# The state space's convolution parted at token 127, and the kernel's head rearranged: x in two halves on two queues, bias rows in the later block

## What was changed

There are five parts. `x` is loaded in two halves, the second one from ScalarE's queue, each with a semaphore. The eight-expert bias rows (64 KB) are moved from the early block to the later one, and the matmul that reads them waits for that block. In the first mixture VectorE instead of ScalarE copies the second turned tile. In the state space the convolution and what follows it is parted at token 127 (127 and 129 tokens) instead of 128, and the first part no longer waits for the second normed tile. There is one filler matmul fewer ahead of the second mixture.

```diff
+CONV_PARTS = ((0, P - 1), (P - 1, TOK))
...
-EARLY_WIDTH = lay(EARLY, [("ident", P), ("bias1", Q * IT), ("bias2", Q), ("wr1", RH), ("br1", 1), ("wr2", E),
-                           ("bias2_rows", P)])
+EARLY_WIDTH = lay(EARLY, [("bias1", Q * IT), ("bias2", Q), ("wr1", RH), ("br1", 1), ("wr2", E), ("ident", P)])
...
-    ("D", 1), ("mu_k", 1), ("mu_r", 1), ("bias2_last_rows", P)])
+    ("D", 1), ("mu_k", 1), ("mu_r", 1), ("bias2_last_rows", P), ("bias2_rows", P)])
...
         @block.sync
         def _(sp):
-            sp.dma_start(x[:, :], x_in).then_inc(x_loaded, 16)
+            sp.dma_start(tile(x, 0), tile(x_in, 0)).then_inc(x_loaded[0], 16)
             sp.dma_start(early[:, :], early_in).then_inc(early_loaded, 16)
...
             def router(f):
-                for t in range(TILES):
+                for t in range(TILES if f else TILES - 1):
                     act.wait_ge(ln_T, TILES * LN_MIX[f] + t + 1)
                     act.activation(tile(xT, t), xh_T_act[t][:, 0:P], ACT.Copy).then_inc(xT_copied, 1)
...
-                for t in range(TILES):
+                for t, (lo, hi) in enumerate(CONV_PARTS):
                     act.wait_ge(a_z_mm, t + 1)
                     act.activation(tile(a_sz, t), a_zin[t][:, 0:P], ACT.Silu).then_inc(a_gate, 1)
                     act.wait_ge(a_conv_mm, t + 1)
-                    act.activation(tile(a_xact, t), a_conv[t][:, 0:P], ACT.Silu, bias=sp_("conv_b")).then_inc(a_act, 1)
+                    act.activation(a_xact[:, lo:hi], a_conv[t][:, 0:hi - lo], ACT.Silu, bias=sp_("conv_b")).then_inc(a_act, 1)
...
+            act.dma_start(tile(x, 1), tile(x_in, 1)).then_inc(x_loaded[1], 16)
             act.preload_act_table_set(SQRT)
...
-                        dve.wait_ge(x_loaded, 16)
+                        dve.wait_ge(x_loaded[t], 16)
...
+            def copy_second():
+
+                dve.wait_ge(ln_T, TILES)
+                dve.tensor_copy(tile(xT, 1), xh_T_act[1][:, 0:P]).then_inc(xT_copied, 1)
...
             def mixture_first():
                 norm(LN_MIX[0])
                 dve.wait_ge(early_loaded, 16)
+                copy_second()
                 router_hidden(0)
...
-                    dve.tensor_scalar(tile(a_relu, t), a_dt[t][:, 0:P], sp_("b_dt"), 0.0, ALU.add, ALU.max)\
+                    dve.tensor_scalar(a_relu[:, lo:hi], a_dt[t][:, 0:hi - lo], sp_("b_dt"), 0.0, ALU.add, ALU.max)\
...
                         pe.wait_ge(logits_read, 1)
+                        pe.wait_ge(side_loaded, 16)
                         for t in range(TILES):
-                            last = pe.matmul(tile(SF, t), tile(wT, t), ep("bias2_rows"), start=True, stop=True)
+                            last = pe.matmul(tile(SF, t), tile(wT, t), sp_("bias2_rows"), start=True, stop=True)
...
-                gate_input(0)
-                pe.wait_ge(a_xn, TILES)
-                for t, b in enumerate(a_conv):
+                for t, (lo, hi) in enumerate(CONV_PARTS):
+                    gate_input(t)
                     for n in range(3):
-                        last = pe.matmul(b[:, 0:P], conv_in[:, n, :], xn_pad[:, t * P + n:(t + 1) * P + n], start=n == 0,
-                                         stop=n == 2)
+                        last = pe.matmul(a_conv[t][:, 0:hi - lo], conv_in[:, n, :], xn_pad[:, lo + n:hi + n],
+                                         start=n == 0, stop=n == 2)
                     last.then_inc(a_conv_mm, 1)
-                    if t == 0:
-                        gate_input(1)
...
-WARM = {"a": (0, 3), "n": 2, "r": (9, 12), "l": 11, "c": 11, "h": 12, "m": 18, "start": 9, "late": 1, "x": 2}
+WARM = {"a": (0, 3), "n": 2, "r": (9, 12), "l": 11, "c": 11, "h": 12, "m": 17, "start": 9, "late": 1, "x": 2}
```

More of the change, by code:

```diff
@@ L225, in macaron_kernel @@
         r_k, r_r, r_v = (z[0], y[1]), (z[1], SA), (z[2], y[2])
-        x_loaded, early_loaded, side_loaded = sem("x_loaded"), sem("early_loaded"), sem("side_loaded")
+        x_loaded = [sem(f"x_loaded{t}") for t in range(TILES)]
+        early_loaded, side_loaded = sem("early_loaded"), sem("side_loaded")
         w1_first_loaded = sem("w1_first_loaded")
@@ L861, in state_space @@
                                       ALU.subtract).then_inc(a_res, 1)
-                for t in range(TILES):
+                for t, (lo, hi) in enumerate(CONV_PARTS):
                     dve.wait_ge(a_dt_mm, t + 1)
-                    dve.tensor_scalar(tile(a_relu, t), a_dt[t][:, 0:P], sp_("b_dt"), 0.0, ALU.add, ALU.max)\
+                    dve.tensor_scalar(a_relu[:, lo:hi], a_dt[t][:, 0:hi - lo], sp_("b_dt"), 0.0, ALU.add, ALU.max)\
                         .then_inc(a_relu_made, 1)
-                for t in range(TILES):
+                for t, (lo, hi) in enumerate(CONV_PARTS):
                     dve.wait_ge(a_relu_made, t + 1)
-                    dve.scalar_tensor_tensor(tile(a_l, t), tile(a_relu, t), -2.0, a_dt[t][:, 0:P], ALU.mult, ALU.add)\
+                    dve.scalar_tensor_tensor(a_l[:, lo:hi], a_relu[:, lo:hi], -2.0, a_dt[t][:, 0:hi - lo], ALU.mult, ALU.add)\
                         .then_inc(a_negabs, 1)
@@ L1203, in gate_input @@
                               stop=True).then_inc(a_z_mm, 1)
-                gate_input(0)
-                pe.wait_ge(a_xn, TILES)
-                for t, b in enumerate(a_conv):
+                for t, (lo, hi) in enumerate(CONV_PARTS):
+                    gate_input(t)
                     for n in range(3):
-                        last = pe.matmul(b[:, 0:P], conv_in[:, n, :], xn_pad[:, t * P + n:(t + 1) * P + n], start=n == 0,
-                                         stop=n == 2)
+                        last = pe.matmul(a_conv[t][:, 0:hi - lo], conv_in[:, n, :], xn_pad[:, lo + n:hi + n],
+                                         start=n == 0, stop=n == 2)
                     last.then_inc(a_conv_mm, 1)
-                    if t == 0:
-                        gate_input(1)
                 pe.wait_ge(setup_done, 1)
                 pe.wait_ge(l_moving_made, 1)
-                for t, b in enumerate(a_dt):
+                for t, (lo, hi) in enumerate(CONV_PARTS):
                     pe.wait_ge(a_act, t + 1)
-                    pe.matmul(b[:, 0:P], prod[:, 0, :], tile(a_xact, t), start=True, stop=True).then_inc(a_dt_mm, 1)
+                    pe.matmul(a_dt[t][:, 0:hi - lo], prod[:, 0, :], a_xact[:, lo:hi], start=True, stop=True)\
+                        .then_inc(a_dt_mm, 1)
                 for b, n in ((y[0], 1), (y[1], 2)):
@@ L1369 @@
         "ident": np.eye(P, dtype=np.float32), "bias1": b1, "bias2": b2, "wr1": d["L0_ffn_Wr1"],
-        "br1": d["L0_ffn_br1"][:, None], "wr2": np.concatenate([d["L0_ffn_Wr2"], d["L0_ffn_br2"][None]]),
-        "bias2_rows": b2.T})
+        "br1": d["L0_ffn_br1"][:, None], "wr2": np.concatenate([d["L0_ffn_Wr2"], d["L0_ffn_br2"][None]])})
     column = {"gamma": "L0_attn_gamma", "beta": "L0_attn_beta", "conv_b": "L0_attn_conv_b", "b_dt": "L0_attn_b_dt",
@@ L1380 @@
         "wv_attnT": d["L1_attn_Wv"].T, "wo": d["L1_attn_Wo"], "pT": d["L1_attn_splat_positions"].T,
-        "bias2_last_rows": np.tile(b2[:, LAST][None], (P, 1)),
+        "bias2_rows": b2.T, "bias2_last_rows": np.tile(b2[:, LAST][None], (P, 1)),
         "logs_rows": np.tile(d["L1_attn_splat_log_scales"][None], (P, 1)),
```

## The program it belongs to

```python
x = x + 0.5 * mixture(norm(x))       # router, top 2 of 8 experts, and one shared expert
x = x + state_space(norm(x))
x = x + 0.5 * mixture(norm(x))       # the same weights again
x = x + 0.5 * channel_mixing(norm(x))
x = x + splat_attention(norm(x))
x = x + 0.5 * channel_mixing(norm(x))

def mixture(x):
    logits = relu(x @ Wr1 + br1) @ Wr2 + br2
    out = silu(x @ Ws1 + bs1) @ Ws2 + bs2
    for e in range(8):
        out += w[e] * (silu(x @ We1[e] + be1[e]) @ We2[e] + be2[e])    # w: 0 but for the top 2

def state_space(x):
    xb, z = split(((x - mu) * rsqrt(var + EPS) * gamma + beta) @ W_in)
    x_act = silu(depthwise_conv(xb, conv_w, width 3, 'SAME') + conv_b)   # token n needs n-1, n, n+1
    delta = softplus(x_act @ W_xp @ W_dt + b_dt)
    h = scan(h * exp(delta * A) + delta * (x_act @ W_Bg @ W_Bp) * x_act)
    return (((x_act @ W_Cg @ W_Cp) * h + x_act * D_skip) * silu(z)) @ W_out
```

## Where the time went without the edit

| | |
|---|---|
| time, median of 3 runs | 100.88 us (100.46 to 101.25) |
| the profiled execution's own time | 100.78 us |
| its span, slowest core | 99.0 us (98.4 to 99.0 over the cores) |
| TensorE busy | 91.1 us, 92% |
| VectorE busy | 73.4 us, 74% |
| ScalarE busy | 65.0 us, 66% |
| granted clock of TensorE | 1.000 of full speed (0.997 on core 0) |
| 0 to 7.73 us: TensorE busy, DMA share, rate | 5.13 us, 0.72, 154 GB/s |
| 7.73 to 14.0 us: TensorE busy, DMA share, rate | 6.27 us, 0.99, 318 GB/s |

### Its profile

One profiled execution on the slowest core, in us unless ns is written; L12 is line 12 of the kernel. 1 busy time (PEld: TensorE's weight loads), 2 busy tenths in 40 slices (PEclk: granted clock), 3 DMA queues, 4 the chain that ended last, 5 costly groups with the idle time before them and its releaser, 6 DMA issues.

```text
span 99.0 us, 1971 instructions; the slowest of 8 cores (98.4 to 99.0 us)
## 1 busy us (share of the span) xinstructions
PE 91.1 (92%) x693; PEld 85.4 (86%) x693; DVE 73.4 (74%) x259; ACT 65.0 (66%) x141; POOL 8.7 (9%) x23
## 2 busy tenths in 40 slices
PE   5979979999999999999989999999999979899680
PEld 5948979999999998889979999999999967887460
DVE  5535497856499699867875995778899888874771
ACT  5166956645845681777538977877777748867860
POOL 1000000009100000038700000000000000120000
PEclk9999999999999999999999999999999999999999
DMA  2999999993000000000000000173000000000001
GB/s 56 158 271 308 319 329 322 320 332 131 0 0 10 0 0 0 0 0 7 0 0 0 0 3 0 46 185 149 0 0 0 7 0 0 0 0 0 3 0 53
DMA packets 2473, 7.45 MB, mean 75 GB/s; under 512 B 280, under 2 KB 800, under 8 KB 2336
## 3 DMA queue, kind: packets, MB, share of 16 engines
q1 hardware_dynamic: 2464, 7.33, 24.8%
HBM read 7.19 MB, written 0.14 MB: 74 GB/s over the span
## 4 chain that ended last, share of the span: by engine, by line
PE 71%; DVE 11%; DMA 8%; ACT 3%; SPq 2%; issue 2%; DVEq 0%
PE y L1078 14%; DMA w_raw<-w 8%; PE z L1012 8%; PE z L1013 7%; PE z L1014 7%; PE y L999 5%; PE y L1012 2%; PE y L1013 2%; PE y L1014 2%; PE y L1173 2%; PE z L1108 1%; DVE xh L556 1%; DVE w_lo L662 1%; PE z L1243 1%; DVE stat L543 1%
## 5 line engine op out<-in xcount | busy, mean ns | idle before, releaser
L416 ACT ACTIVATE hidden<-z,early_params 128x256 f32<-128x256 f32 x72 | 30.0, 471 | 14.8 <-PE z L1014 13.4
L1012 PE MATMUL z<-xT_hi,w_hi 128*128 128x256 f32 x64 | 19.2, 300 | 0.5 <-DVE w_lo L662 0.5
L1014 PE MATMUL z<-xT_hi,w_lo 128*128 128x256 f32 x64 | 18.0, 281 | 0.0
L1013 PE MATMUL z<-xT_lo,w_hi 128*128 128x256 f32 x64 | 18.0, 281 | 0.0
L1078 PE MATMUL y<-w_raw,hidden 128*128 128x128 f32 x136 | 16.5, 275 | 0.0
L1078 PEld LDWEIGHTS y<-w_raw,hidden 128*128 128x128 f32 x136 | 15.9, 192 | 0.1
L1012 PEld LDWEIGHTS z<-xT_hi,w_hi 128*128 128x128 f32 x64 | 12.1, 189 | 0.9 <-ACT hidden L416 0.7
L1013 PEld LDWEIGHTS z<-xT_lo,w_hi 128*128 128x128 f32 x64 | 12.1, 189 | 0.1
L1014 PEld LDWEIGHTS z<-xT_hi,w_lo 128*128 128x128 f32 x64 | 12.1, 188 | 0.0
L744 DVE TENSOR_TENSOR h_lo<-hidden,h_hi 128x512 fp32r<-128x512 f32 x14 | 9.7, 690 | 2.0 <-ACT h_hi L444 1.6
L678 DVE SCALAR_TENSOR_TENSOR x_res<-y,half_gates,x_res 128x128 f32<-128x128 f32 x16 | 4.9, 346 | 4.0 <-PE y L1078 3.8
(11 more groups left out here) (258 smaller groups left out, 188.4 us busy)
## 6 DMA issues: line engine op xcount, KB each, us to landing
w_raw<-w SPq DMA_DIRECT2D x8, 512.0 KB, 10.4
side_params<-side SPq DMA_DIRECT2D x1, 1221.0 KB, 16.2
w_raw<-w SPq DMA_DIRECT2D x2, 256.0 KB, 5.3
w_bc<-w_rows SPq DMA_DIRECT2D x1, 512.0 KB, 5.9
w_bc<-w_rows SPq DMA_DIRECT2D x1, 384.0 KB, 6.4
early_params<-early SPq DMA_DIRECT2D x1, 171.0 KB, 2.8
x_res<-x SPq DMA_DIRECT2D x1, 128.0 KB, 2.3
out<-x_res SPq DMA_DIRECT2D x2, 64.0 KB, 1.7
```

The source lines that it names most:

```text
L416: last = act.activation(h_of(q, i + n2), z[j % Z_BANKS][:, n2 * TOK:(n2 + 1) * TOK], ACT.Silu, bias=bias1(q, i + n2))
L1012: pe.matmul(dst, hi, m_hi, start=start, stop=False)
L1013: pe.matmul(dst, hi, m_lo, start=False, stop=False)
L1014: return pe.matmul(dst, lo, m_hi, start=False, stop=stop)
```

## A guess before measuring

Two waits were taken to bound it: first hidden-layer weights in the head, the second normed tile in the state space. 0.15 + 0.2 + 0.05 = 0.4 us off 100.88 gave about 100.5 us, range 99.9 to 101.0.

## Timing with the edit

Change in run time: -0.48%.

| | before | after |
|---|---|---|
| median of 30 runs | 100.79 us | 100.39 us |
| span of the profiled run, slowest core | 99.0 us (core 1) | 98.5 us (core 5) |
| mean span of the eight cores, profiled run | 98.65 us | 98.14 us |

The ratio is 0.9952 with a 95% interval of 0.9939 to 0.9965: the kernel became 0.35% to 0.6% faster, and the ratio itself stands for 0.48 us. Runs in which one die was disturbed are left out of the ratio, in both kernels.

A forecast was written before the change was run, and what follows sets the result against it.

The forecast's parts named there:

- The state space, 0.2 us: First convolution, parted at token 127, needs tile 0 alone; its matmuls start at 41.25 instead of 41.45: 0.2 us, passed on in full.
- The head, 0.15 us: Kernel's start: 64 KB of bias rows leave the queue ahead of the first hidden-layer weights; 0.2 to 0.4 us, counted as 0.15.
- The claim behind it: Around each stage: TensorE is busy before and after, so an earlier start keeps its lead to the end; no size of its own.
- The filler, 0.05 us: Ahead of the second mixture: one filler matmul fewer is 0.13 us, 0.05 counted, as the second normed tile is only just ready.
- The slower rival, 101.1 us: Head: second queue's x packets interleave with early block and first weights, which land 0.6 us later; 101.1 us, no separate chance.

## Review

### Why the kernel became 0.4 us faster, and what the prediction had right and wrong

**The time.** 100.5 us were forecast, within 99.9 to 101.0, as a gain of 0.4 us inside 1%. Measured were 100.39 us against 100.79 us, a ratio of 0.9952 (0.9939 to 0.9965), or 0.48 us. The total held, but of its three terms one was worth nothing, and another was read from a wait that did not pace most cores. That they came out near the total is in part luck.

**The main cause** is a pair of waits, each some 0.2 us shorter. One is the first convolution's wait for the second normed tile: with the parting alone the kernel took 0.9982 of the time before, and the stretch from the gate matmul in front of the convolution to the second activation behind it fell from 2.29 to 2.06 us. The other is a wait for weights in the first mixture, ahead of which 64 KB fewer stand in the queue: with the bias rows alone moved to the later block the kernel took 0.9983 of the time before, and with 64 KB added to the early block instead, 1.0035. Which weights are waited for was read from the traces: on seven of eight cores those of expert 2 (the shared expert is number 0), the first ones that VectorE has to split into a high and a low part.

**The state space, 0.2 us: right.** The prediction said that the first part needs tile 0 alone, that TensorE is the chain from there to the second activation and that the rest passes the gain on in full. The traces show 0.23 us less from the start of the state space's preparation to the router of the second mixture (13.39 to 13.16 us in the mean of the cores), and 47.07 against 47.05 us from there to the end, so nothing was given back. With the parts of 127 and 129 tokens kept but the wait put back, 2.28 to 2.29 us returned on all eight cores, so the wait is all of it. One detail of the sum was off: it took the matmuls' start to move by 0.2 us, from 41.45 to 41.25. Against the gate matmul it moved by 0.13 us; the weight loads in front of them moved by 0.24 us, and the six matmuls then took 0.83 us instead of 0.94 us.

**The head, 0.15 us: the mechanism right in part, the wait named wrongly.** The prediction said that the only thing in the head that can move the end is the 64 KB leaving the queue ahead of the weights, and that x in halves and the copy by VectorE shorten only a chain with slack. Both were borne out: with x in halves and VectorE's copy alone the kernel was no faster (1.0023), with the rows alone moved it was (0.9983). The mean span of the cores fell by 0.16 us there, about the 0.15 us that was counted. Of the two rates in the sum, the 318 GB/s behind the start fits (0.21 us for 64 KB), not the average of 154 GB/s (0.4 us), and x did take twice as many packets. But the step that failed is "The first hidden-layer product waits for its 256 KB of weights", as the wait that ends last. It was read from the slowest core alone, where TensorE stood idle 0.73 us for them. On the other seven cores TensorE waited at most 0.4 us for them, and the path ran through a later load: VectorE stood idle 1.0 to 1.8 us until expert 2's weights landed, then worked 3.40 us on the weights of experts 2 and 3 and on the gates, and on six of the seven TensorE took expert 3's weights 0.12 us after it had finished. From the start of that work to the state space it was 27.23 to 27.28 us on seven cores. With the rows loaded by themselves between experts 1 and 2, the first product came as early as with the rows moved (6.64 and 6.63 us) and expert 2's weights later, and the kernel was no faster (1.0009). The number came out because the same 64 KB stand ahead of both loads, which is luck as far as the named wait goes.

The claim behind it, that TensorE is busy before and after each stage and an earlier start keeps its lead, holds only behind that point. Busy time does not show it: on core 0 of before TensorE's matmuls count as busy for 10.00 of the 10 us from 14 to 24 us, and yet its weight loads have a gap of 0.16 us there, listed as "issue", which ends 0.12 us after VectorE has made expert 3's low part.

**The filler, 0.05 us: wrong.** The prediction priced a filler at 0.13 us and counted 0.05. With the parting alone and 18 fillers, the stretch from the state space's preparation to the second mixture's router is 13.16 us, as with 17 in the whole change. With 17 the copy of the first turned tile came about 0.03 us earlier behind the gate matmul (10.12 against 10.15 us), but the router waits for the second one, which did not move (10.38 us in both).

**The slower rival, 101.1 us**, in which x's packets on the second queue put off the early block and the first weights by 0.6 us: not seen at that size. A trace of it may lie in the 1.0023 of the halves alone. The Trainium skill, "DMA: Bandwidth & Descriptors", section "Queues, rings and completion order", says that each DMA engine takes turns between the queues it has work for, packet by packet; no run here shows the turns.

**What stays open.** The parts are timed one at a time and the whole on another chip. The parting and the bias rows multiply to 0.9982 x 0.9983 = 0.9965, with the halves of x and VectorE's copy (1.0023) to 0.9988; the whole is 0.9952. The parts' mean spans add up to -0.26 - 0.16 + 0.05 = -0.37 us, nearer to the 0.40 us between the medians. So the two waits account for most of the gain but not surely for all of it. The whole change was not run beside its parts or without the halves, so whether the halves and the copy cost or gain anything in it is not known, and they were not tried apart from each other.

### What to carry to other kernels

When the cores run the same program, read the start of a chain on every core before naming the load that bounds it; the stretch whose length does not vary (27.25 us behind the cast) tells which event paces, and the slowest core's chain may be the exception. Data needed late are worth moving behind data needed early even when they are small: 64 KB ahead of the weights cost about 0.2 us here, at the rate of the queue. A cut at an odd place (127 instead of 128) is worth it where one element of halo makes a whole tile wait; the gain is the wait, and an operation of 127 or 129 columns took what one of 128 does (0.83 us for six matmuls of any of them, where they need not wait).

### What the runs showed of the hardware that was not expected

The same load takes very different times on the eight cores of one run: the first 256 KB of weights landed 4.0 to 6.1 us after their issue in the profile of before, and x let the statistics start at 2.76 to 3.58 us. This spread is larger than the whole effect of the change, and it goes with a slowest core that is another one in each run.

The 18 ones-matmuls that open TensorE's work took 3.70 us on core 1 of before and 4.21 us on core 5 of after, and the router's two matmuls of 256 columns 0.70 us there and 1.15 us here. For both cores the table by stretches lists a granted clock of 1.00 (2.4 GHz) from 0 to 8 us, so the granted clock does not tell these two cores apart. The cause was not looked for.

The lower clock of the experiments' chips lies in one stretch. On core 4 of the kernel with the parting alone the granted clock was 0.81 from 14 to 26 us and 1.00 from 30 us on. From VectorE's first cast to the state space it took 29.25 us there, 28.43 us on core 0 of the same run and 27.25 us in the profile of before, while the state space with the parting took 13.16 and 13.18 us on these two cores, as in the whole change on its own chip (13.16 us), and all that follows 47.08 and 47.10 us (47.07 us before).
